# Two-layer sparse graph attention: the gathers of layer 1 in another order, paced by short Pool operations

## What was changed

It changes only the Pool engine's program. `records` takes a range of tiles; after each run of four gathers Pool no longer waits for their landing but fills the scratch tile `mean_w` (128 x 512 f32) twice with zeros (`pause`). `mean` is split in two, and each half stands between two runs of four `neighbours`. In the stream steps 8 to 11 third 0 is gathered as far as its columns are known: three runs in steps 8, 9 and 10 and two in step 11, each behind a `folded` count of the next step (44 tiles instead of 32 so far). In the drain the last chunk of third 1 is gathered behind the second chunk of third 2.

```diff
+                def pause():
+                    for _ in range(2):
+                        link(pool.memset(mean_w[:], 0.0))
+
-                def records(g, i):
-                    for t in range(i * Q, (i + 1) * Q):
+                def records(g, first, last):
+                    for t in range(first, last):
                         pool.indirect_dma_start(
                             out=E[g][:, t, :], out_offset=None, in_=tables[g],
                             in_offset=bass.IndirectOffsetOnAxis(ap=idx_near[:, t, g:g + 1], axis=0)
-                        ).then_inc(E_r[g][i], 16)
+                        ).then_inc(E_r[g][t // Q], 16)
                         if t % FEW == FEW - 1:
-                            pool.wait_ge(E_r[g][i], 16 * (t - i * Q + 1))
+                            pause()
...
                 for n in range(1, NB):
-                    neighbours(n - 1, 0, HALF)
+                    neighbours(n - 1, 0, 4)
                     if n >= 2:
-                        mean(n - 2)
-                    neighbours(n - 1, HALF, BG)
+                        scale_mean(n - 2)
+                    neighbours(n - 1, 4, 8)
+                    if n >= 2:
+                        add_mean(n - 2)
+                    neighbours(n - 1, 8, BG)
                     if n == EARLY:
                         pool.wait_ge(inp_summed, 1)
                         third_stored(0)
                     if n >= EARLY:
-                        records(0, n - EARLY)
+                        for k in range(3):
+                            first = 12 * (n - EARLY) + 4 * k
+                            if first + 4 <= FROM[n]:
+                                pool.wait_ge(folded, min((FROM[n] + SIZES[n]) * G + 2 * k + 2, T * G))
+                                records(0, first, first + 4)
                 pool.wait_ge(folded, T * G)
+                scale_mean(NB - 2)
+                add_mean(NB - 2)
                 third_stored(1)
-                records(1, 0)
-                records(1, 1)
-                mean(NB - 2)
-                neighbours(NB - 1, 0, HALF)
-                mean(NB - 1)
-                neighbours(NB - 1, HALF, BG)
-                for i in range(2, NQ):
-                    records(1, i)
-                for i in range(NB - EARLY, NQ):
-                    records(0, i)
+                records(1, 0, 2 * Q)
+                neighbours(NB - 1, 0, 4)
+                scale_mean(NB - 1)
+                neighbours(NB - 1, 4, 8)
+                add_mean(NB - 1)
+                neighbours(NB - 1, 8, BG)
+                records(1, 2 * Q, 5 * Q)
+                records(0, FROM[NB - 1], T)
                 third_stored(2)
-                for i in range(NQ):
-                    records(2, i)
+                records(2, 0, 2 * Q)
+                records(1, 5 * Q, T)
+                records(2, 2 * Q, T)
```

More of the change, by code:

```diff
@@ L793, in neighbours, with scale_mean @@
                         ).then_inc(X_r[b], 16)
-                def mean(b):
+                def scale_mean(b):
                     if b == 0:
                         pool.wait_ge(mean_kept, 1)
-                    pool.wait_ge(hx_r, b + 1)
                     pool.wait_ge(empty_r, b + 1)
@@ L803, in mean, with add_mean @@
                                             empty_all[:, tiles(b)].unsqueeze(2).broadcast_to([P, size, D]), ALU.mult))
-                    pool.tensor_tensor(x_all[:, tiles(b), :], x_all[:, tiles(b), :], mean_w[:, 0:size], ALU.add
+                def add_mean(b):
+                    pool.wait_ge(hx_r, b + 1)
+                    pool.tensor_tensor(x_all[:, tiles(b), :], x_all[:, tiles(b), :], mean_w[:, 0:SIZES[b]], ALU.add
                                        ).then_inc(mean_added, 1)
                     pool.wait_ge(mean_added, b + 1)
-                def records(g, i):
-                    for t in range(i * Q, (i + 1) * Q):
+                def pause():
[3 more added lines that the diff above has]
+                    for t in range(first, last):
                         pool.indirect_dma_start(
@@ L823, in _ @@
                 EARLY = 8
-                HALF = BG // 2
                 for n in range(1, NB):
-                    neighbours(n - 1, 0, HALF)
+                    neighbours(n - 1, 0, 4)
                     if n >= 2:
-                        mean(n - 2)
-                    neighbours(n - 1, HALF, BG)
+                        scale_mean(n - 2)
[3 more added lines that the diff above has]
+                    neighbours(n - 1, 8, BG)
                     if n == EARLY:
```

## The computation

```python
# x (6144, 128) f32; adj (6144, 6144) int32, bernoulli(0.000325521)
def L0(xx_anchor, input, adj, weight):
    anchor_adj = einsum('md,de,ne->mn', xx_anchor, weight, input)
    scores = where(adj > 0, anchor_adj, NEG_PAD)
    return softmax(scores / 0.07, axis=1) @ input

def L1(input, W, a, adj, M):
    h = input @ W
    e = leaky_relu((h @ a[:128, 0])[:, None] + (h @ a[128:, 0])[None, :], 0.2)
    valid = (adj > 0) & (h.sum(axis=1) != 0)[None, :]
    att = where(valid, softmax(where(valid, e, NEG), axis=1), 0.0)
    L = valid.sum(axis=1); top = att.max(axis=1)
    attention = where(att >= THR, att, 0.0) * L[:, None]
    attention = where((top > THR)[:, None], attention, 0.0)
    return elu(h + attention @ h)

h = maximum(layernorm(x), 0.0); x = x + L0(h, L0_input, adj, L0_weight)
h = maximum(layernorm(x), 0.0); x = x + L1(h, L1_W, L1_a, adj, 6144)
```

## Where the time went without the edit

| | |
|---|---|
| median of 3 runs | 780.8 us |
| the profiled execution | 790.29 us, span 788.7 us |
| VectorE (DVE) busy | 516.2 us, 65% |
| TensorE busy | 412.1 us, 52% |
| ScalarE (ACT) busy | 410.0 us, 52% |
| Pool busy | 323.8 us, 41% |
| gathers of `neighbours` / of `records` | 132 into X and 12 into the arena / 144 |

### One profiled run, no edit

How to read it: one execution, slowest core, us unless ns; L and a number is a source line. 1 busy time by engine, 2 the same in 40 slices (tenths; PEclk the granted TensorE clock), 3 DMA queues, 4 the chain that set the end, 5 groups by cost and what they waited for, 6 DMA issues and landing times.

```text
span 788.7 us, 9476 instructions
## 1 busy us (share of the span) xinstructions
PE 412.1 (52%) x2947; PEld 278.3 (35%) x2947; DVE 516.2 (65%) x1921; ACT 410.0 (52%) x424; POOL 323.8 (41%) x352
## 2 busy tenths in 40 slices
PE   3342637676677666676567586655105200154573
PEld 0010314334353434353344354345105100154563
DVE  0029657989898989798778687785154100369895
ACT  4456766778878788878578586613002000012212
POOL 5000221515151525242617364565766555566500
PEclk9566868798988898889779677955655555566777
DMA  8999697999999999999899999222122312123322
GB/s 326 422 420 415 246 329 293 325 360 306 381 313 389 320 392 318 383 310 390 277 334 335 303 345 315 75 58 42 47 49 48 79 40 41 39 54 89 90 95 84
DMA packets 37478, 186.78 MB, mean 237 GB/s; under 512 B 7856, under 2 KB 8112, under 8 KB 18864
## 3 DMA queue, kind: packets, MB, share of 16 engines
q1 hardware_dynamic: 28208, 167.02, 55.6%
q0 software_dynamic: 9216, 19.11, 12.1%
HBM read 179.73 MB, written 6.37 MB: 236 GB/s over the span
## 4 chain that ended last, share of the span: by engine, by line
DVE 34%; DMA 18%; POOL 14%; issue 14%; PE 10%; ACT 8%; another core or an unknown queue 1%; SPq 0%; POOLq 0%; DVEq 0%; ACTq 0%
DMA arena<-in_adj 10%; POOL arena L811 7%; DMA arena<-table,idx_near 6%; ACT arena L861 6%; PE K L1412 4%; DMA E<-table,idx_near 3%; POOL E L811 2%; DVE keys L1017 2%; PE G L1623 2%; DVE s_e L1124 2%; POOL X L790 1%; POOL arena L790 1%; DVE RTp L1182 1%; DVE G L1123 1%
## 5 line engine op out<-in xcount | busy, mean ns | idle before, releaser
L861 ACT ACTIVATE arena<-arena,half_c 128x2048 bf16<-128x2048 int32 x144 | 283.3, 1998 | 70.9 <-DMA arena<-in_adj 52.5
L790 POOL DMA_INDIRECT X<-in_L_gnn_input,idx_all x132 | 129.7, 982 | 305.2 <-DVE idx_near L1096 236.3
L1412 PE MATMUL K<-arena,bits 128*128 128x512 bf16 x576 | 171.4, 439 | 21.7 <-ACT arena L861 20.8
L811 POOL DMA_INDIRECT arena<-table,idx_near x96 | 99.3, 1035 | 70.8 <-DMA arena<-table,idx_near 44.4
L1412 PEld LDWEIGHTS K<-arena,bits 128*128 128x128 bf16 x576 | 59.7, 109 | 94.2 <-ACT arena L861 28.0
L1017 DVE MAX8 keys<-K 128x8 int32<-128x128 f32 x192 | 42.5, 283 | 55.0 <-PE K L1412 55.0
L811 POOL DMA_INDIRECT E<-table,idx_near x48 | 45.3, 943 | 40.2 <-DMA E<-table,idx_near 25.9
L1424 PE MATMUL G<-g,R_all 128*128 128x128 bf16 x324 | 29.5, 250 | 43.4 <-DVE s_e L1124 28.4
L1410 PE MATMUL K<-key_add,key_one 128*128 128x512 bf16 x48 | 21.7, 453 | 54.0 <-DVE keys L1017 30.3
L1424 PEld LDWEIGHTS G<-g,R_all 128*128 128x128 fp8e4 x324 | 24.4, 114 | 53.2 <-issue 32.4
L982 ACT ACTIVATE cand<-cand,zero_c 128x128 f32<-128x128 f32 x6 | 2.4, 402 | 75.2 <-DVE cand L1313 72.2
(11 more groups left out here) (244 smaller groups left out, 1035.8 us busy)
## 6 DMA issues: line engine op xcount, KB each, us to landing
arena<-in_adj SPq DMA_DIRECT2D x144, 1024.0 KB
table<-hs SPq DMA_DIRECT2D x12, 262.0 KB
hs<-table SPq DMA_DIRECT2D x12, 262.0 KB
E<-in_L_gnn_input SPq DMA_DIRECT2D x1, 3072.0 KB, 23.8
out_x<-x_all SPq DMA_DIRECT2D x12, 256.0 KB
x_all<-in_x SPq DMA_DIRECT2D x1, 2560.0 KB, 17.5
X<-in_L_gnn_input,idx_all POOLq DMA_INDIRECT x132
arena<-table,idx_near POOLq DMA_INDIRECT x96, 2.7
```

Source lines behind the costliest of these rows:

```text
L790: pool.indirect_dma_start(out=x_of(b)[:, e, :], out_offset=None, in_=inp, in_offset=bass.IndirectOffsetOnAxis(ap=idx_all[:, at:at + 1], ax ...
L811: pool.indirect_dma_start(out=E[g][:, t, :], out_offset=None, in_=tables[g], in_offset=bass.IndirectOffsetOnAxis(ap=idx_near[:, t, g:g + 1 ...
L861: nc.scalar.activation(sign[:, load % RING, :], ring[:, load % RING, :], ACT.Sign, bias=half_c[:], scale=1.0).then_inc(signed, 1)
L1412: last = mm(bank_[:], bits[:, third * TB + j, :], sign[:, load % RING, j * FOLD:(j + 1) * FOLD], start=False, stop=(third == G - 1 and j = ...
```

## A guess before measuring

Pool's gather order and pace were taken to bind from the stream's end to layer 1's third take, then VectorE. Three fewer runs and 21 cheaper ones save 37 us: 780.8 - 37 = 744 us, range 735 to 758.

## Measured

New time over old: 0.966, so faster.

The changed kernel takes 755.31 us (median of 4 runs, 753.51 to 761.64) against 781.97 us for the kernel before (median of 4 runs, 780.02 to 783.97); the ratio is 0.966 with a 95% interval from 0.9619 to 0.9702, 27 us less. The forecast was 744 us with a range of 735 to 758.

The account below looks back on a forecast made before the run.

Parts of the forecast that it names:

- Where the kernel is bound: From the adjacency stream's end to layer 1's third take, Pool's gathers bind; afterwards VectorE sets the pace until the span's end.
- The price of a run: Pool's four gathers: two fills replace about 2.0 us of landing wait, so 6.84 us becomes 6.05, 0.79 less.
- The sum in the drain: Before layer 1's third take: 3 x 6.84 + 21 x 0.79 = 37 us less, so 667 us instead of 703.88.
- The last table store: Before the last third's gathers: done at 620.49 us before, now ready at 616 as Pool arrives at 617.
- Twelve more gathers in the stream: In the DMA-bound adjacency stream, the added gathers may cost some microseconds; no term in the sum.
- that the drain starts when it did: At the adjacency stream's end: the 37 us sum gave no term to a later end.
- Order and pace: Before the third take: order saves three runs, 3 x 6.84 us; pace makes 21 runs 0.79 us cheaper; both added.
- The strongest way to a slower kernel: Gathers pile up in their queue: runs cost 8.5 us or more, stream held 15 us, about 792 us; slower: chance 0.03.

## Afterwards

### Why the prediction came out as it did

The time fell by 27 us (781.97 to 755.31), into the forecast range; the likeliest value, 744 us, was 11 us too low. The main cause of the gain is that Pool no longer waits for a landing after each run of four gathers: with that alone done to the kernel before, it took 766.84 us beside 784.34, 17.5 us less, and with the waits put back into the changed kernel it took 780.86. The rest, 11.5 us by the medians (766.84 to 755.31), is what the new order and the other new places of Pool's operations bring together, and only where the waits are gone. Three marks are used below: the first gather of block 10's layer-0 neighbours, which comes at the stream's end; the third take of layer 1, the VectorE instruction that waits for all gathers of the third chunk; and the end of the span. The drain is the stretch between the first two.

**Where the kernel is bound (right).** The forecast was that Pool's gathers bind it from the stream's end to the third take of layer 1, and VectorE behind it. The third take was to come at 667 us and came at 673.90. From the third take to the end of the span all profiles show about the same, 79.3 to 84.8 us, however early the take came. Putting the last chunk of the second third ahead of the last third made the first take 12.6 us later and left the third take (674.39 us against 673.90) and the span (754.6 against 754.0) alone.

**The price of a run (about right, from a wrong count).** Two fills in place of the landing wait were to bring a run of four from 6.84 to 6.05 us. The 6.84 was read as 164.10 us for 24 runs, but the stretch ends where the 24th run starts:

```profile
742.99 0.94 POOL L811 DMA_INDIRECT arena<-table,idx_near  x1 [2.58 <-DMA arena<-table,idx_near]
...
747.21 0.94 POOL L811 DMA_INDIRECT arena<-table,idx_near  x1 [0.30 <-issue]
```

It holds 23 runs, of 7.13 us on average, as the landing waits differ in length and some gathers take longer than 0.94 us. The 18 runs that count, those from the last block's neighbours to the third take, had a mean of 6.96 us, and the 15 in the changed kernel one of 6.25 (6.32 in its second profile). A run without a long gather took 6.08, with 1.12 us for the pair of fills. So a run became 0.64 to 0.71 us cheaper and not 0.79. Single gathers of 1.2 to 1.9 us, beside multiplies on VectorE, lie behind the difference between 6.08 and 6.25; the text had said that gathers may slow beside a busier vector engine, but gave that no term in the sum.

**The sum in the drain (right, 1 to 4 us too high).** The sum was 20.5 us for three runs fewer before the third take and 16.6 us for 21 cheaper ones, 37 us. From the first gather of block 10's neighbours to the third take the kernel before took 204.1 and 205.6 us in two profiles, the changed one 169.9 and 171.4: 33 to 36 us. With the measured means the same sum gives 3 x 6.96 + 21 x 0.64 to 0.71 = 34 to 36 us.

**The last table store (right).** It was to be ready at 616 us, as Pool arrives at 617. The tables were complete at 620.42 us, and Pool's first gather of the last third started at 622.95, straight behind its own fill.

**Twelve more gathers in the stream (no cost found).** The change has four more gathers in each of the stream steps 8, 9 and 10. The text let them cost the stream some microseconds, and put nothing into the sum. The stream did end later, but for another reason. Taking all twelve layer-1 gathers out of step 10 left the start of block 10's neighbours where it was, at 504.66 us, with Pool idle for 22.46 us ahead of it, and added 18.9 us to the drain. And with all of the added gathers in the stream, but the neighbours in two runs of six as before, that start was 496.11 us, within the 494.96 to 499.83 of the kernel before.

**The step that failed: that the drain starts when it did.** The sum took the stream's end over from the kernel before, 3 to 9 us too early by two profiles of each. But the change also cuts the neighbours of each stream step into three runs of four with the two Pool operations of the mean apart between them, and the forecast never priced that. Block 10's neighbours start at 504.00 and 503.19 us in the changed kernel, at 499.83 and 494.96 in the kernel before. With two runs of six back in the stream, and all else as changed, they start at 496.11 us, and the kernel takes 750.33 us where the changed one beside it takes 753.72. So 3 us (by the medians) to 7 us (by the profiles) of the missing 11 are the price of that split. Not Pool alone is later with it: ScalarE's last conversion of adjacency data starts at 504.77 us in the changed kernel and at 495.98 with the two runs of six. What in the split makes the stream later stays open. It is not the waits on the count of folded loads that the change puts ahead of layer 1's gathers in the stream, since none of them ever held Pool up, and without them the start was 506.11 us and the time 755.86. Whether another place of these gathers within a step would help was not tested.

**The profile that the sum was read from.** Its execution took 790.29 us, 9.5 us more than the median that the 37 us were taken from. A second profile of the same kernel took 784.05 us, with 4.9 us less before block 10, 1.6 us more in the drain and 2.9 us less behind the third take. The spans of the two first profiles differ by 34.7 us, the medians by 27. Part of that 34.7 was the long execution, and a tail of 84.8 us against 80.1 is no gain of the change.

**Order and pace lean on each other.** The sum added them as if they were independent. In the drain they nearly are: the order takes 20 to 22 us there with the waits in place (184.0 us against 204.1 and 205.6) and 19.4 without. In the whole they are not: the new order with the old landing waits took 780.86 us beside 784.34, which is no clear difference. With twelve gathers in a stream step the waits, one of them 6.63 us long beside the adjacency loads, push block 10's neighbours to 509.31 us, 5 us behind the changed kernel. By the medians the new order, with the split, is worth 3.5 us with the waits and 11.5 us without.

**The strongest way to a slower kernel (did not come).** It was that gathers without landing waits pile up in their queue, for about 792 us. That figure does not follow from its own terms: 21 runs of 8.5 us against 24 of 6.84 are 14 us more, and with 15 us for the stream it would be about 810. Without waits and without fills the kernel took 740.10 us. The 32nd gather in a row there started at 653.65 us and had landed by 656.36, 2.7 us later; the median from issue to landing of such gathers in the changed kernel is 2.7 us too. This is how the landing wait is to be read: in the kernel before, the last gather of the first run ended on Pool after 0.94 us and Pool then stood idle for another 2.02. The Trainium skill, page "Perfetto Trace Analysis", section "DMA Instruction — SWDGE (GPSIMD)", says that such a record ends when the descriptors have been generated, not when the data has moved. The trace agrees: 0.94 us on the record, 2.7 us to the landing. Pool's own time per gather, 1.25 us from one start to the next, is the price that adds up.

### What to carry to other kernels

When one engine only issues transfers, count its instructions up to the mark that the end hangs on, and ask of each wait who needs it there: here the consumer already waits for the landing, and the issuer's own waits cost about 2 us for each four gathers. A rearrangement must be summed at the latest binding mark (here the third take), and its small companions in an earlier stage need a price too. Count the intervals between two marks, not the instructions at them. Read the sum from two profiles of the kernel before, or check how far the profiled execution is from the median.

### What the runs showed that was not expected

The fills that replace the waits were a cost and no help: without them 740.10 us against 755.31. What stops Pool then is another thing, the last store of the table, for which it waits 5.36 us once.

A gather on Pool is stretched while VectorE multiplies `RT_all` by the weights. The timelines of VectorE and of Pool in the changed kernel:

```profile
679.57 1.76 DVE L1371 TENSOR_TENSOR RTp<-RT_all,above 128x1536 f32<-128x1536 fp8e4 x1
```

```profile
679.65 2.51 POOL L819 DMA_INDIRECT arena<-table,idx_near  x1 [0.27 <-POOL mean_w L814]
682.46 0.94 POOL L819 DMA_INDIRECT arena<-table,idx_near  x1 [0.30 <-issue]
```

The gather that starts 0.08 us behind the multiply takes 2.51 us and ends 0.83 us behind it (682.16 against 681.33); the next takes 0.94 again. From 650 us on each of the eight gathers that start during such a multiply takes 1.68 to 2.54 us, as if its own work began only at the multiply's end; one that had started 0.35 us ahead of it is not stretched. It costs 0.7 to 1.6 us each time. The kernel before shows it too: its gather at 696.14 us, 1.05 us into such a multiply, took 1.53 us and ended 0.82 us behind it. So do the short 128x384 TENSOR_TENSOR operations of the takes: one that ran from 620.20 to 620.74 us in the changed kernel has a gather of 1.36 us beside it, which ended at 621.56, again 0.82 us behind. With the neighbours in two runs of six one gather started 0.02 us into such a multiply and took 0.95 us, and the next one was stretched. The Trainium skill, page "SBUF — State Buffer", section "Who interferes with whom", says that a multiply of this kind with both inputs in SBUF contends with a GpSimd instruction that reads SBUF, and infers that it leaves the generation of descriptors alone. The measurement decides here: these gathers are held up, though whether by a read of their indices or by something else no run of this study separates.
